# Four row and output places in an expert loop, with routing scatters and planning spread out

### Which function is being tuned?

```
logits = xm @ Wg;  probs = softmax(logits);  topk_p, topk_i = top_k(probs, 2)
order  = argsort(topk_i.reshape(-1))          # 8192 (token, expert) pairs, sorted by expert
xs     = xm[order // 2]
y      = gate * (relu(xs @ W1[e] + b1[e]) @ W2[e] + b2[e])    # e = expert of the row
out    = zeros.at[order // 2].add(y)
x      = layernorm(xm + out)
```

### What does the change do?

Rows, destinations and weighed outputs have four places each (the new ones in buffers that attention has left); the transposed rows, the unweighed outputs and the PSUM banks keep two. SyncE now issues rows and up weights of the same tile together. The scatters of the last batch go one for each tile from tile 10 on, where they went two for each from tile 6 on. The planning is cut in ten pieces: for the first tables they stand every third unit of the last batch's attention (four blocks, two units apart, before), for the second one after each of the tiles 12 to 21 (two blocks at tiles 6 and 7 before). The rest of the tail spreads over twelve tiles where it had eight, with two transposes moved into attention. The tiles ahead of the loops are unrolled up to 24 on TensorE, ScalarE and VectorE (8 before) and 28 on GpSimd (16 before).

```diff
+R_SLOTS = 4
-LOOP_START, LOOP_END = 8, (MOE_TILES - 2) // W1_SLOTS * W1_SLOTS
-SP_LOOP, POOL_LOOP = 44, 16
-TAILS_AT = 12
+LOOP_START, LOOP_END = 24, (MOE_TILES - 2) // W1_SLOTS * W1_SLOTS
+SP_LOOP, POOL_LOOP = 44, 28
+TAILS_AT = 20
-PLAN_AT = 74
+PLAN_AT, PLAN_EVERY, PLAN_STAGES = 56, 3, 10
+LAST_JOBS = {3 * PER_G + 16: ("at", 0), 3 * PER_G + 18: ("at", 1)}
-TAIL = [("pv", 0), ("at", 0), ("pv", 1), ("at", 1), ("pv", 2), ("wo", 0), ("acc", 7), ("wo", 1), ("ot", 7),
-        ("tile", 0), ("norm", 0), ("at", 2), ("at", 3),
...
-        ("tile", 4), ("rk", 0), ("lg", 2), ("place", 0),
-        ("tile", 5), ("lg", 3), ("route", 1),
-        ("tile", 6), ("rk", 1), ("place", 1),
-        ("tile", 7)]
-SCATTERS_FROM = 6
+TAIL = [("pv", 0), ("wo", 0), ("pv", 1), ("wo", 1), ("pv", 2), ("acc", 7),
+        ("tile", 0), ("ot", 7), ("norm", 0),
+        ("tile", 1), ("at", 2), ("at", 3),
...
+        ("tile", 9), ("rk", 1), ("gates", 1), ("send", 0),
+        ("tile", 10), ("place", 1),
+        ("tile", 11), ("send", 1)]
+TAIL += [step for k in range(PLAN_STAGES) for step in (("tile", 12 + k), ("plan", k))]
+TAIL += [("tile", n) for n in range(12 + PLAN_STAGES, LOOP_START)]
+SCATTERS_FROM = 10
-        y = x_in[:, 0]
-        xs = kr[:, 0:2 * ROW].rearrange("p (i n) -> p i n", i=2)
+        y = x_in[:].rearrange("p i t n -> p (i t) n")
+        xs = [home[:, i * ROW:(i + 1) * ROW] for home in (kr, latent) for i in range(2)]
...
                     if not first:
-                        sp.wait_ge(s_xsT_ps, n - 1)
-                        sp.wait_ge(c_dest, 3 * n - 3)
+                        sp.wait_ge(s_xsT_ps, n - R_SLOTS + 1)
+                        sp.wait_ge(c_dest, 3 * n - 3 * (R_SLOTS - 1))
...
                 with sp.Fori(SP_LOOP // W1_SLOTS, LOOP_END // W1_SLOTS) as four:
                     for k in range(W1_SLOTS):
-                        load_rows(W1_SLOTS * four + k, k % 2)
-                        load_up(W1_SLOTS * four + k + 2, (k + 2) % W1_SLOTS)
+                        load_rows(W1_SLOTS * four + k, k)
+                        load_up(W1_SLOTS * four + k, k)
...
+                        if b == B - 1 and u >= PLAN_AT and (u - PLAN_AT) % PLAN_EVERY == 0:
+                            plan_stage((u - PLAN_AT) // PLAN_EVERY, False)
...
                     if not first:
-                        dve.wait_ge(s_yst[slot], (n - slot) * 8)
+                        dve.wait_ge(s_yst[slot], (n - slot) * 8 - 16 * (R_SLOTS // 2 - 1))
...
+                def add_rows(n, held):
+
+                    slot = held % 2
+                    if not isinstance(n, int) or n >= 2:
                         before = pool.value_load(guard[0:1, bass.ds(n, 1)], min_val=16, max_val=16 * MOE_TILES)
                         pool.wait_ge(s_yst[slot], (n - slot) * 8)
                         pool.wait_ge(s_yst[1 - slot], before)
+                    elif n == 1:
+                        pool.wait_ge(s_yst[0], 16)
+                    pool.wait_ge(s_gate, n + 1)
+                    pool.wait_ge(s_dest, n + 1)
...
+                def turn(n):
+                    add_rows(n - 1, (n - 1) % R_SLOTS)
+                    m = n - SCATTERS_FROM
+                    if 0 <= m < 2 * TILES:
+                        scatter(B - 1, m, m // TILES)
```

More of the change, by code:

```diff
@@ L156 @@
 BIAS_AT = 2 * PER_G + 12
-TAIL = [("pv", 0), ("at", 0), ("pv", 1), ("at", 1), ("pv", 2), ("wo", 0), ("acc", 7), ("wo", 1), ("ot", 7),
-        ("tile", 0), ("norm", 0), ("at", 2), ("at", 3),
-        ("tile", 1), ("wo", 2), ("wo", 3), ("x1t", 0), ("x1t", 1),
-        ("tile", 2), ("lg", 0), ("norm", 1),
-        ("tile", 3), ("lg", 1), ("route", 0), ("x1t", 2), ("x1t", 3),
-        ("tile", 4), ("rk", 0), ("lg", 2), ("place", 0),
-        ("tile", 5), ("lg", 3), ("route", 1),
-        ("tile", 6), ("rk", 1), ("place", 1),
-        ("tile", 7)]
-TAIL_ACC = (("at", 3), ("wo", 3), ("x1t", 1), ("lg", 1), ("x1t", 3), ("lg", 2), ("rk", 1))
-SCATTERS_FROM = 6
+TAIL = [("pv", 0), ("wo", 0), ("pv", 1), ("wo", 1), ("pv", 2), ("acc", 7),
+        ("tile", 0), ("ot", 7), ("norm", 0),
+        ("tile", 1), ("at", 2), ("at", 3),
+        ("tile", 2), ("wo", 2), ("wo", 3),
+        ("tile", 3), ("x1t", 0), ("x1t", 1), ("norm", 1),
+        ("tile", 4), ("lg", 0),
+        ("tile", 5), ("lg", 1), ("x1t", 2), ("x1t", 3),
+        ("tile", 6), ("route", 0), ("lg", 2),
+        ("tile", 7), ("rk", 0), ("gates", 0), ("lg", 3),
+        ("tile", 8), ("place", 0), ("route", 1),
+        ("tile", 9), ("rk", 1), ("gates", 1), ("send", 0),
[3 more added lines that the diff above has]
+TAIL += [("tile", n) for n in range(12 + PLAN_STAGES, LOOP_START)]
+TAIL_ACC = (("at", 2), ("wo", 2), ("x1t", 0), ("lg", 0), ("x1t", 2), ("lg", 2), ("lg", 3))
+SCATTERS_FROM = 10
 def banks_before(sequence):
@@ L257, in layer @@
         row_gate = sb("row_gate", [P, MOE_TILES])
-        dest = sb("dest", [P, 2, 1], U32)
+        dest = sb("dest", [P, R_SLOTS, 1], U32)
         dummy = sb("padding_rows", [P, 2, 1])
@@ L299, in layer @@
         c_tab = sem("table_chain")
-        s_xs = [sem(f"rows_loaded{i}") for i in range(2)]
+        s_xs = [sem(f"rows_loaded{i}") for i in range(R_SLOTS)]
         s_w1 = [sem(f"up_weights_loaded{i}") for i in range(W1_SLOTS)]
@@ L477, in load_rows @@
                     if not first:
-                        sp.wait_ge(s_xsT_ps, n - 1)
-                        sp.wait_ge(c_dest, 3 * n - 3)
+                        sp.wait_ge(s_xsT_ps, n - R_SLOTS + 1)
+                        sp.wait_ge(c_dest, 3 * n - 3 * (R_SLOTS - 1))
                     sp.nop(nofuse=True)
-                    sp.dma_start(xs[:, slot, :], xs_d[bass.ds(row, P), :]).then_inc(s_xs[slot], 16)
+                    sp.dma_start(xs[slot], xs_d[bass.ds(row, P), :]).then_inc(s_xs[slot], 16)
                 def load_up(n, slot, first=False):
@@ L507, in _ @@
                     load_up(n, n, True)
-                for n in range(2, SP_LOOP):
-                    if n == SECOND - 2:
+                for n in range(2, R_SLOTS):
+                    load_rows(n, n, True)
+                for n in range(4, SP_LOOP):
+                    if n == SECOND:
                         second_part()
-                    load_rows(n, n % 2)
-                    load_up(n + 2, (n + 2) % W1_SLOTS)
-                    if n == 7:
+                    load_rows(n, n % R_SLOTS)
+                    load_up(n, n % W1_SLOTS)
+                    if n == 10:
                         sp.wait_ge(s_x1, 8 * B)
@@ L726, in body @@
                             job("v", FIRST_V[u], 0)
+                        if b == B - 1 and u in LAST_JOBS:
+                            job(*LAST_JOBS[u], b)
                         if u in MISC_JOBS:
@@ L750, in _, with rows_t @@
                     body(b, b > 0, b < B - 1)
-                def rows_t(n, slot, first=False):
-                    pe.wait_ge(s_xs[slot], 16 * (n // 2 + 1) if isinstance(n, int) else (n - slot) * 8 + 16)
+                def rows_t(n, held, loads, first=False):
+                    slot = held % 2
+                    pe.wait_ge(s_xs[held], 16 * loads)
                     if not first:
@@ L756, in rows_t @@
                         mm = nc.tensor.transpose(ps_x[slot][:, dt * P:(dt + 1) * P],
-                                                 xs[:, slot, dt * P:(dt + 1) * P], ident[:])
+                                                 xs[held][:, dt * P:(dt + 1) * P], ident[:])
                     mm.then_inc(s_xsT_ps, 1)
@@ L786, in turn @@
                     if not static or n + 1 < MOE_TILES:
-                        rows_t(n + 1, (k + 1) % 2, static and n < 1)
+                        rows_t(n + 1, (k + 1) % R_SLOTS, loads + (k % R_SLOTS + 1) // R_SLOTS, static and n < 1)
                     if not static or n < MOE_TILES:
@@ L800, in _ @@
                             pe.wait_ge(s_exp, B * NU)
-                            rows_t(0, 0, True)
+                            rows_t(0, 0, 1, True)
                         turn(n, n, n // W1_SLOTS + 1)
@@ L884, in body @@
                             evac("v", FIRST_V[u - 1], 0)
+                        if b == B - 1 and u - 1 in LAST_JOBS:
+                            evac(*LAST_JOBS[u - 1], b)
                         if u - 1 in MISC_JOBS and MISC_JOBS[u - 1][0] in ACT_TAKES:
@@ L1156, in plan_step @@
                     dve.wait_ge(c_tab, plan_steps.next())
[L1158 to L1184, removed]
-                    lo, hi = (SECOND, NT) if second else (0, SECOND)
[L1187 to L1197, removed]
@@ L1199, in rows_of_tiles @@
-                def rows_of_tiles(second):
-                    lo, hi = (SECOND, NT) if second else (0, SECOND)
-                    n, sh = hi - lo, [P, hi - lo, E]
-                    te, ru, rr, r128 = tile_expert[:, lo:hi], tile_u[:, 0:n], tile_r[:, 0:n], t128[:, 0:n]
[L1204 to L1211, removed]
-                    plan_step(nc.vector.tensor_scalar(te, te, float(E - 1), None, ALU.min))
```

(169 more changed lines are left out.)

13 lines of the change are left out of this document (2 added, 11 removed).

### What does the profiler show before the change?

The page is one execution under the profiler, slowest core; times in us unless marked ns, Lnnn a source line. Parts: engine busy times, 40 slices in busy tenths (PEclk is TensorE's granted clock), DMA queues, the critical chain, the costliest instruction groups (busy, mean ns, idle before and its releaser), DMA issues.

```text
span 905.3 us, 20015 instructions
## 1 busy us (share of the span) xinstructions
PE 781.4 (86%) x5787; PEld 436.3 (48%) x5788; DVE 477.6 (53%) x1466; ACT 466.7 (52%) x882; POOL 319.7 (35%) x445
## 2 busy tenths in 40 slices
PE   6988999999999999999988787678899988898940
PEld 3322333433334333334322276567777877777730
DVE  2465566678666876666786745622222222222225
ACT  2468666676776586676757622132333333333317
POOL 2122122223561315451236612364333333333325
PEclk9699999999999999999999899799999999999985
DMA  7001700010120011020101244678777777666649
GB/s 197 1 2 61 266 2 1 2 48 31 42 93 27 32 41 48 16 81 1 47 2 54 89 136 100 165 204 227 182 181 180 182 185 177 171 176 179 155 98 303
DMA packets 75285, 94.64 MB, mean 105 GB/s; under 512 B 9712, under 2 KB 54608, under 8 KB 75088
## 3 DMA queue, kind: packets, MB, share of 16 engines
q1 hardware_dynamic: 60528, 74.82, 27.0%
q0 software_dynamic: 13296, 17.83, 10.4%
q10 hardware_dynamic: 1392, 1.12, 0.5%
HBM read 66.34 MB, written 27.41 MB: 104 GB/s over the span
## 4 chain that ended last, share of the span: by engine, by line
PE 58%; DVE 12%; DMA 10%; issue 8%; ACT 5%; DVEq 3%; POOL 3%; SPq 1%; ACTq 0%; POOLq 0%
PE scores L686 15%; PE acc L706 11%; DMA kr<-expert_in_scratch 8%; PE scores L768 8%; PE scores L779 7%; ACT p_sb L819 4%; PE misc L637 3%; PE scores L620 3%; DVEq L1263 2%; DVE p_sb L1106 2%; PE misc L614 2%; PE scores L756 2%; PE misc L625 2%; PE misc L594 1%; POOL frs L1424 1%
## 5 line engine op out<-in xcount | busy, mean ns | idle before, releaser
L819 ACT ACTIVATE p_sb<-scores 128x1024 f32<-128x1024 f32 (+3 forms) x384 | 295.1, 815 | 152.4 <-PE scores L686 152.4
L1106 DVE TENSOR_SCALAR p_sb<-p_sb 128x1024 f32<-128x1024 f32 (+3 forms) x384 | 226.8, 603 | 116.3 <-ACT p_sb L819 113.1
L1335 POOL TENSOR_SCALAR_AFFINE_SELECT p_sb<-p_sb 128x256 f32<-128x256 f32 x256 | 111.0, 446 | 327.2 <-DVE p_sb L1106 327.2
L686 PE MATMUL scores<-heads 32*128 32x512 f32 (+3 forms) x1536 | 180.6, 539 | 22.1 <-ACT p_sb L819 19.2
L1387 POOL DMA_INDIRECT x_scratch<-x_in,dest x71 | 110.7, 1559 | 211.9 <-DMA x_scratch<-x_in,dest 116.0
L706 PE MATMUL acc<-p_sb,v_aug 128*17 128x512 f32 (+3 forms) x1536 | 163.2, 498 | 2.6 <-DVE p_sb L1106 2.4
L918 ACT ACTIVATE x_t<-scores,b_t 128x128 f32<-128x128 f32 x284 | 81.2, 368 | 155.9 <-PE scores L768 149.1
L768 PE MATMUL scores<-x_t,w_sb 128*128 128x128 f32 x1136 | 144.8, 282 | 0.2 <-ACT x_t L909 0.2
L1264 DVE TENSOR_TENSOR x_t<-scores,b_sb 128x256 f32<-128x256 f32 x71 | 30.1, 424 | 212.3 <-PE scores L779 189.7
L768 PEld LDWEIGHTS scores<-x_t,w_sb 128*128 128x128 f32 x1136 | 137.2, 197 | 1.7 <-ACT x_t L909 0.5
L779 PE MATMUL scores<-w_sb,x_t 128*128 x568 | 134.5, 380 | 0.2 <-ACT x_t L918 0.2
(11 more groups left out here) (166 smaller groups left out, 546.9 us busy)
## 6 DMA issues: line engine op xcount, KB each, us to landing
w_sb<-in_L_ffn_W_dram SPq DMA_DIRECT2D x79, 512.0 KB, 3.9
kr<-expert_in_scratch SPq DMA_DIRECT2D x71, 130.0 KB, 2.3
x_in<-in_L_attn_x_dram SPq DMA_DIRECT2D x16, 256.0 KB, 4.1
z<-in_L_attn_x_dram SPq DMA_DIRECT2D x4, 1024.0 KB, 5.9
x_scratch<-z SPq DMA_DIRECT2D x4, 1024.0 KB, 4.4
p_sb<-x_scratch SPq DMA_DIRECT2D x8, 512.0 KB, 7.4
out_dram<-p_sb SPq DMA_DIRECT2D x8, 512.0 KB, 3.1
expert_in_scratch<-plan SPq DMA_DIRECT2D x9, 130.0 KB, 4.1
```

The costliest lines, as they stand in the source:

```text
L686: mm = nc.tensor.matmul(scores[:, SCORES_AT[b, u + j // 2] % S_SLOTS, j % 2, o:CHUNK], heads[rows, g % 2, 1, kt * P:(kt + 1) * P], heads[r ...
L819: nc.scalar.activation(p_sb[:, u % P_SLOTS, :, o:CHUNK], scores[:, SCORES_AT[b, u] % S_SLOTS, :, o:CHUNK], ACT.Exp, scale=SCALE).then_inc( ...
L1106: nc.vector.tensor_scalar(pp, pp, EXP_LO, EXP_HI, ALU.max, ALU.min).then_inc(s_clip, 1)
L1335: nc.gpsimd.affine_select(out=pp, in_=pp, compare_op=ALU.is_ge, fill=0.0, base=0, pattern=[[0, 2], [1, P]], channel_multiplier=-1).then_in ...
```

### What were the times without the change?

| | |
|---|---|
| time, median of 3 runs | 902.73 us (901.93 to 906.05) |
| profiled execution's own time | 907.03 us |
| its span in the trace | 905.3 us |
| PE / VectorE / ScalarE / GpSimd busy | 781.4 / 477.6 / 466.7 / 319.7 us |
| chain that ended last | PE 58%, DVE 12%, DMA 10%, issue 8% |
| load of rows, issue to landing, median | 2.3 us (130 KB, 71 times) |
| load of up weights, issue to landing, median | 3.9 us (512 KB) |

### What did the forecast say?

The prediction took the ring of row loads to bound the expert tiles, with TensorE setting the pace once it opened. Its terms, 16 + 14 + 3 = 33 us, took 902.7 to 870 us, range 857 to 889 in eight cases of ten.

### Did it help?

New time over old: 0.9238, so faster.

| | before | after |
|---|---|---|
| time, median | 902.33 us (4 runs) | 834.68 us (4 runs, 832.71 to 834.98) |
| ratio | | 0.9238 (0.9209 to 0.9267) |
| span of the profiled execution | 905.3 us | 833.2 us |
| PE busy | 781.4 us, 86% | 755.8 us, 91% |

The kernel became 7.6% faster, some 68 us, where 33 had been forecast. The first fence has PE's waits from the first tile to the last, after the change (line waited for: us in total, times, longest); the rows of before that answer to it are the earlier trace rows.

A forecast was written before the change was run, and what follows sets the result against it.

The forecast's parts named there:

- the ring of row loads opens and TensorE sets the pace: Expert tiles: with four places loads go out two tiles earlier, about 8 us against 2.04 us landing, so TensorE stops waiting.
- the floor of 3.97 us for a tile: Expert tiles: TensorE alone needs 0.44 + 1.79 + 1.74 = 3.97 us a tile, against 4.39 us measured after 660 us.
- 16 were counted: Expert tiles after 660 us: of TensorE's 19.3 us of waits for rows, 16 us gone.
- the discount for the DMA: Expert tiles: 16 of 19.3 us later and 14 of 22.0 us earlier row waits go; fuller DMA may eat gain.
- 14 us for the first 24 tiles: Expert tiles up to 660 us: of 22.0 us of row waits 14 go; scatters and planning still run there, but thinner.
- 3 us for the planning and a smoother start: Start of the expert tiles and planning cut up in attention: some 3 us more gained, an estimate.
- The rival in the forecast, adds that wait for adds: Expert tiles: adds or up weights keep 4.39 us a tile, no gain, about 905 us; within 0.5% was given 0.05.

### Why the prediction had the cause right and the size wrong

The main cause of the outcome is the four places for rows, destinations and weighed outputs. Put into the old kernel alone, without the planning, the tail and the scatters of the change, they took 52.3 of the 68 us (900.95 to 848.64 us), and the changed kernel with two places again took 895.72 us. The places form a ring: a load goes out only when its place is free again. With two places the load of a tile's rows was sent only when the tile two back had been transposed and VectorE had read its routing values; TensorE waited for it, and a tile took 4.41 us. With four it takes 3.73, TensorE's own time.

- **Right: the ring of row loads opens and TensorE sets the pace.** TensorE's waits for rows fell from 41.3 us to 0.5.
- **Wrong: the floor of 3.97 us for a tile.** The forecast added transposes, up product and down product, 0.44 + 1.79 + 1.74 us, from the old chain of waits. There the transposes had just waited for their rows, so the end of one step and the start of the next stood one after the other. In an unbroken stream they overlap: the transposes take 0.22 us of the chain, and the tile 3.73. This is how the timeline has two tiles before the change, the second one with no wait listed:

```profile
642.01 1.89 PE L779 MATMUL scores<-w_sb,x_t 128*128 x8
643.97 0.44 PE L756 MATMUL scores<-ident,kr 128*128 128x128 f32 x2
644.26 2.05 PE L768 MATMUL scores<-x_t,w_sb 128*128 128x128 f32 x16
```

  and the same place in a tile after it:

```profile
641.32 1.89 PE L791 MATMUL scores<-w_sb,x_t 128*128 x8
643.05 0.38 PE L768 MATMUL scores<-ident,latent 128*128 128x128 f32 x2
643.26 1.95 PE L780 MATMUL scores<-x_t,w_sb 128*128 128x128 f32 x16
```

  From the start of the down product to that of the up product it is 2.25 us before (642.01 to 644.26) and 1.94 after (641.32 to 643.26), 0.31 us more, while the records leave a gap of 0.07 and no list shows a wait. There was one, for this tile's rows, as the chain of waits before the change has it (start, us):

```profile
641.69 2.24 DMA kr<-expert_in_scratch
```

  The rows landed at 643.93 us and the transposes started 0.04 later. In the stream they start 1.73 us after the start of the down product, 0.16 before its recorded end, which the profile models; by that they could have started here at 643.74. So 0.23 of the 0.31 us are waiting that the lists miss, since they count from that modelled end and leave out so short a gap, and 0.08 are a later start of the up product behind transposes that waited. So the later stretch gave 31.1 us where 16 were counted: 19.7 of listed waits from tile 24 to 70, and about 0.25 for each of 46 tiles beside them. The Trainium skill (TensorE: Matmul & The Clock Gate, on what happens when a matmul is issued, step by step) says that in a stream one matmul's drain hides under the next one's fill, and that a single one pays for it; the trace agrees, with 1.73 us from the down product to the transposes in the stream against a recorded 1.89 for the product itself.
- **Wrong: the discount for the DMA.** The forecast kept 11 of the 41 us of waits, because scatters and planning would still run beside the earlier tiles and the traffic would meet faster ones. The DMA engines did fill, to a busy share of 1.04 and 270 GB/s between 600 and 620 us, and TensorE was busy all the 20 us. Even with two scatters for each tile instead of one, the time stayed at 835.04 us. Loads landed later (the median of the up weights rose from 3.9 to 4.4 us), but with a lead of four tiles that cost nothing here.
- **Wrong: 14 us for the first 24 tiles.** They gave 28.8: 21.0 by the four places, some 7 by the wider tail (the last batch's projection, norm and routing over twelve tiles instead of eight, with the second planning in pieces). Beside the waits, TensorE's granted clock had stood at half three times there, 13.7 us in all, after or during waits for VectorE (1.6 and 1.9 us) and for rows (3.0 and 5.5 us); after the change it did so once, 3.4 us, behind a wait of 2.0 us for VectorE. That is at most 6.8 us lost against 1.7. The windows around the three falls before the change (length, busy us of PE, PEld, DVE, ACT, POOL, then PEclk, DMA share, GB/s):

```profile
553.00:557.00 4.00, 3.98 (x21) 3.75 (x22) 2.63 (x23) 1.47 (x4) 1.64 (x1) 0.62 0.58 157
567.00:571.00 4.00, 3.66 (x18) 3.66 (x19) 2.36 (x21) 0.49 (x2) 1.55 (x1) 0.57 0.87 263
581.00:588.00 7.00, 3.52 (x17) 3.52 (x18) 5.83 (x27) 0.37 (x1) 2.70 (x2) 0.52 0.43 110
```

  A tile has 26 matmuls and takes 3.73 us at full clock; here 4 us hold 21 and 18, and 7 us hold 17. The wider tail pays only together with the four places: in the changed kernel with two it left this stretch at 130.4 us, against 129.5 before.
- **Too small: 3 us for the planning and a smoother start.** TensorE reached the first tile 8.1 us sooner after the last batch's bias transpose; 5.2 of these are the planning in ten pieces (alone it took the kernel from 900.95 to 896.34 us). Before, the last block kept VectorE from the softmax, TensorE was busy 1.63 of 4 us, and its clock stood at half for 6.8 us. The other 2.9 came with the new order of work ahead of the first tile, whose parts were not tried apart.
- **The rival in the forecast, adds that wait for adds, is real, but four places for the outputs ride it out.** With four places for the rows and two for the outputs the kernel took 867.49 us, 19 more than with four of both: VectorE waited 87.6 us for adds to land, and in the worst place two adds that must follow one another started 7.0 us apart against 3.73 for a tile. The adds still wait for one another after the change, but no tile from 24 on started later than 3.74 us after the one before. The forecast had the adds as a reason for no gain at all, and not as the next ring, which deepening the rows alone would have met.

### What carries over to other kernels?

When an engine waits a little in nearly every tile, the gain of a deeper ring can be more than the sum of its listed waits, here by about 0.25 us a tile: the list counts a wait only from the modelled end of the matmul before, while without the wait the next one would have started ahead of that end. So take the floor of a tile from a stretch without waits, from start to start, not from the chain. Give depth to every buffer of the ring in one go (rows, destinations, outputs), since the next ring shows only when the first is open: rows alone gave 33 us, rows and outputs 52. The order of work depends on it too: spreading the side work of the tail gave nothing while the ring was closed and some 7 us when it was open. The Trainium skill (Trainium Kernel Development and Optimization, Best Practices) advises double buffers to overlap DMA with compute; here two places were not enough, 4.41 us a tile against 3.73 with four.

### What did the runs show of the hardware that was not expected?

- In the loop with four places for the rows and two for the outputs, the indirect adds of 128 rows took 3.8 to 6.0 us from start to landing between 638 and 815 us, with a median of 5.1; in the kernel before, the last one of all, behind the last loads, took 3.8 us.
- DMA engines that were full for 20 us (1.04, 270 GB/s) did not hold up a loop whose loads are sent four tiles ahead.
- The first 475 us, which the change leaves alone but for two of the ten planning pieces, took 468.8 to 475.1 us in these executions. It goes with the granted clock after the first 15 us: 468.8 us with no stretch at half clock, 470.5 with one of 3.4 us, 472.4 with two, 471.7 with one of 6.8 us, 475.1 with one of 13.7 us (25 to 39 us from the start), so each stretch cost about half its length. Unchanged code took 468.9 in one execution and 475.1 in another.
